# Routing choices made four tiles at a time, with the expert bias table loaded early and two weight loads held back

## The chip, the cores and the metric

The kernel runs on the 8 cores of one Trainium2 chip. Each core takes two of the sixteen sequences and shares nothing with the others. The metric is device microseconds of the slowest core, and the times shown are medians of several executions. "Engines" are TensorE (PE, matmuls), VectorE (DVE), ScalarE (ACT), GpSimd (POOL, which here only issues transfers) and SyncE (SP, which issues transfers too).

## What is computed

One transformer layer with adaptive norms. `x` is 16 sequences of 2048 tokens of 1024 values; all of it is float32 in memory.

```python
sa, ca, ga, sb, cb, gb = silu(c) @ wmod                 # one row of each for a sequence
ga, gb = sign(ga) * max(|ga|, 0.25), sign(gb) * max(|gb|, 0.25)
h = layernorm(x) * (1 + ca) + sa
x = x + ga * (attention(h, Wq, Wk, Wv) @ Wo + bo)       # softmax over 16 x 16 heads, summed over tokens
h = layernorm(x) * (1 + cb) + sb
scores = max(h @ gate_W + gate_b, 1e-4)                 # 8 experts
p = softmax(scores); top two experts of each token; w = max(p, 0.1), made to sum to 1 over the two
x = x + gb * sum over the two experts e of w[e] * (h @ expert_W[e] + expert_b[e]) / 2
```

## The kernel before

**Tiles and sequences.** A sequence is 16 tiles of 128 tokens (`NT` = 16); a core has 32 (`NU`). The first part (to 350 us) builds the attention of both sequences. Two parts matter here.

**The output phase** (about 358 to 616 us) runs over tiles 0 to 31. In iteration `a`, TensorE does the output projection of tile `a` (`output`, L620, with the bias row at L623), in most iterations a part of the second sequence's values (`values`, L602), the transposes of tile `a-2` (`turn2`, L635) and the gate logits of tile `a-3` (`gate`, L649: eight small matmuls into eight columns of a PSUM bank, `psG` for the first sequence, `psC` for the second). VectorE's `out_tile(i)` adds the projection to the `x` tile (L959), does the two last steps of the norm of the tile before (`out_factors`) and the statistics of this one (L966 to L970). ScalarE takes the square root (L1294), writes the normed tile `h2b` (L1302), copies the transposes to `h2T` (L1311) and the values to `SCR` (L1287). SyncE loads `x` tiles into three buffers (`out_load`, L1478), stores the sum (`x1_store`, L1489) and the normed tile to a scratch in memory (`h2_store`, L1495). The output projection of tile `i` waits for VectorE's add of tile `i-2`.

**The routing** of a sequence is VectorE's, put into the same loop by hand: `choose(0)` after tile 18, `weigh(0)` after 19, `place(0)` after 20, two `onehot` steps after each of the tiles 21 to 24, `finish(0)` after 26. `choose(n)` is ten instructions over all 16 tiles at once, from the gate logits to the mask `M` of the two best experts (L995 to L1016, five of them on 16 x 8 x 8 = 1024 elements a partition). ScalarE does the exponentials of its differences (`gate_exps`, L1315). TensorE's `ranks(n)` (L656, L657, before output projection 20) needs the mask, and `table(n, c)` (L664, iterations 22 to 25) needs the one-hot rows. `finish` leaves the index table `idx`. The second sequence's `choose(1)` stands after the loop, and its other steps lie between the first expert blocks.

**The expert phase** runs over 78 blocks of 128 gathered rows, 39 of each sequence (`NJ`), in the order `ORDER`: seven blocks of the first sequence (`LEAD`), then both in turn. For a block, POOL gathers the rows (`gather`, L1387), TensorE transposes them (`turn3`, L697), ScalarE copies them with scale and shift into `hgT` (L1366), TensorE multiplies with the expert's weights (L717) and adds the bias with a row of the table `ball8` (L723), VectorE weighs the result into one of six buffers (`combine`, L1156), and POOL scatters it with an add to the output (`scatter`, L1401); a scatter waits until the one before of its sequence has landed. `expert(0)` waits for the table (`d_bex`), and blocks up to 7 of the first sequence for their expert's weights (`d_ex`).

**POOL's order.** One list, all on one software queue: weights of experts 0 to 3 early; when output projection 16 is done, the weights of expert 4 (L1373); the gathers of the first seven blocks, which wait for `finish(0)`; the weights of expert 5; when the values are done, those of expert 6; when output projection 30 is done, the table (`ball8`, L1443, two transfers of 8 KB) and the weights of expert 7; then the scatters, with the further gathers between them.

**Memory.** `ball8` lies in the expert phase's scratch, `spare` is an unused place of the same size, and the routing's own arrays lie in 16 KB for each sequence: the first sequence's over `H1T` of the second (free once half of the values are made), the second's over `WO` (free after the last output projection).

## Time and profile before

| what | us |
|---|---|
| median of 3 runs | 1032.85 (1031.24 to 1131.62) |
| the profiled execution | 1026.54 |
| its span on the slowest core, 5 | 1025.0 |
| spans of the eight cores | 1017.8 to 1025.0 |
| TensorE busy on core 5 | 852.2 |
| VectorE busy on core 5 | 442.2 |
| ScalarE busy on core 5 | 475.9 |
| POOL busy on core 5 | 219.9 |

All rows are of one execution. The span runs from the first to the last instruction of a core; the execution's own time is 1.5 us more. Times in the rows are from the span's start.

### The profile page before, as it was taken

The numbers are of one execution on the slowest core, as the hardware profiler recorded it, in microseconds if no ns is written. First come the engines' busy times: TensorE is split into PE (matmuls) and PEld (weight loads), VectorE is DVE, ScalarE is ACT, GpSimd is POOL, SyncE is SP. The second block draws the span as 40 slices with busy tenths as digits, with TensorE's granted clock in tenths as the row PEclk, the third lists the DMA queues.
The fourth block names the chain that finished last, engine by engine and source line by source line (L and its number), as shares of the span: only waits on it lengthen the run. The fifth ranks groups of instructions, "written<-read, shape, count | busy, mean of one in ns | idle before, by whom it ended". The sixth has DMA issues, their size and how long they took to land.

```text
span 1025.0 us, 16775 instructions; the slowest of 8 cores (1017.8 to 1025.0 us)
## 1 busy us (share of the span) xinstructions
PE 852.2 (83%) x5264; PEld 418.3 (41%) x5264; DVE 442.2 (43%) x763; ACT 475.9 (46%) x1022; POOL 219.9 (21%) x183
## 2 busy tenths in 40 slices
PE   3544588898999898999789934869999999998994
PEld 1112244455544443444345422434444444443441
DVE  1468958841232634443776424723333232332321
ACT  3112234442326634556544434426666665665662
POOL 0100000000000000000000400136554556564553
PEclk9767799999999999999889976979999999998997
DMA  8895372378677399668554899549988989898988
GB/s 254 209 230 147 121 165 87 102 130 142 100 116 117 55 189 267 192 191 198 181 180 155 232 232 151 84 84 183 178 156 156 178 166 189 165 181 159 183 156 125
DMA packets 58777, 166.27 MB, mean 162 GB/s; under 512 B 7668, under 2 KB 7684, under 8 KB 58696
## 3 DMA queue, kind: packets, MB, share of 16 engines
q0 software_dynamic: 35616, 95.14, 55.2%
q1 hardware_dynamic: 23080, 70.06, 21.1%
q8 instruction: 50, 0.82, 0.3%
q14 instruction: 31, 0.25, 0.1%
HBM read 131.32 MB, written 67.64 MB: 194 GB/s over the span
## 4 chain that ended last, share of the span: by engine, by line
PE 38%; DMA 36%; issue 10%; DVE 8%; ACT 4%; SPq 2%; POOL 1%; another core or an unknown queue 1%; DVEq 0%; POOLq 0%; ACTq 0%
DMA out<-ysb,idx 25%; PE psC L540 6%; DMA ball<-ball 4%; PE psB L620 4%; PE psC L602 4%; PE psA L602 3%; PE psA L717 3%; DMA xo<-x 2%; PE psB L602 2%; PE psA L620 2%; PE psA L473 2%; DMA WM<-wmod 2%; DMA xb<-x 2%; PE psB L717 2%; DVE lnst L872 2%
## 5 line engine op out<-in xcount | busy, mean ns | idle before, releaser
L1401 POOL DMA_INDIRECT out<-ysb,idx x78 | 124.3, 1594 | 205.9 <-DMA out<-ysb,idx 121.3
L717 PE MATMUL psA<-EXP,hgT 128*128 x624 | 147.0, 390 | 11.8 <-DMA ball<-ball 9.4
L1366 ACT ACTIVATE hgT<-psC,shift,scale 128x128 bf16<-128x128 bf16 x312 | 113.2, 468 | 82.2 <-PE psC L697 77.9
L1366 ACT ACTIVATE hgT<-psT,shift,scale 128x128 bf16<-128x128 bf16 x312 | 113.3, 470 | 80.5 <-PE psT L697 72.7
L717 PE MATMUL psB<-EXP,hgT 128*128 x624 | 146.8, 390 | 1.7 <-ACT hgT L1366 1.0
L1156 DVE SCALAR_TENSOR_TENSOR ysb<-psB,wsl,gb 128x1024 f32<-128x1024 f32 x39 | 50.0, 1283 | 131.8 <-PE psB L723 113.0
L1156 DVE SCALAR_TENSOR_TENSOR ysb<-psA,wsl,gb 128x1024 f32<-128x1024 f32 x39 | 50.1, 1284 | 126.8 <-PE psA L723 105.5
L1387 POOL DMA_INDIRECT hg<-h2scr,idx x78 | 76.8, 984 | 129.4 <-issue 128.6
L717 PEld LDWEIGHTS psA<-EXP,hgT 128*128 128x128 bf16 x624 | 61.0, 100 | 81.6 <-issue 21.0
L717 PEld LDWEIGHTS psB<-EXP,hgT 128*128 128x128 bf16 x624 | 61.0, 100 | 70.9 <-issue 9.9
L1287 ACT ACTIVATE SCR<-psC 64x256 bf16<-64x256 f32 (+1 forms) x88 | 41.8, 475 | 49.2 <-PE psC L602 48.4
L540 PE MATMUL psC<-WK,G 128*128 128x512 bf16 x256 | 63.3, 392 | 0.4 <-DVE shiftb L830 0.4
L463 PE MATMUL psT<-id,HR 128*128 128x128 bf16 x256 | 21.6, 233 | 46.6 <-DVE lnst L887 31.8
L602 PE MATMUL psC<-H1T,WVP 128*128 128x512 bf16 x256 | 59.1, 380 | 0.0
L1233 ACT ACTIVATE lnst<-lnst 128x1 f32<-128x1 f32 x32 | 6.4, 200 | 90.4 <-DVE lnst L876 90.4
L959 DVE TENSOR_TENSOR xo<-xo,psA 128x1024 f32<-128x1024 f32 x16 | 19.5, 1220 | 64.1 <-PE psA L623 41.6
L635 PE MATMUL psT<-id,h2b 128*128 128x128 bf16 x256 | 20.4, 225 | 31.7 <-ACT h2T L1311 31.3
L872 DVE BATCH_NORM_STATS2 lnst<-xb 128x6 f32<-128x512 f32 x64 | 40.9, 681 | 10.2 <-DMA xb<-x 10.2
L1373 POOL DMA_DIRECT2D EXP<-expw x8 | 7.2, 899 | 177.4 <-PE psB L623 109.1
L895 DVE SCALAR_TENSOR_TENSOR HR<-t,lnst,sarep 128x1024 bf16<-128x1024 f32 x32 | 41.1, 1285 | 9.3 <-PE psA L473 4.9
L1238 ACT ACTIVATE H1T<-psT 128x1024 bf16<-128x1024 bf16 x32 | 32.5, 1017 | 20.3 <-PE psT L463 20.3
L966 DVE BATCH_NORM_STATS2 lnst<-xo 128x6 f32<-128x512 f32 x64 | 41.2, 685 | 0.1
(225 smaller groups left out, 1200.3 us busy)
## 6 DMA issues: line engine op xcount, KB each, us to landing
xb<-x SPq DMA_DIRECT2D x32, 512.0 KB, 3.5
xo<-x SPq DMA_DIRECT2D x32, 512.0 KB, 4.1
EXP<-expw POOLq DMA_DIRECT2D x8, 2048.0 KB, 31.9
out<-xo SPq DMA_DIRECT2D x32, 512.0 KB, 4.9
WM<-wmod SPq DMA_DIRECT2D x16, 512.0 KB, 18.2
h2scr<-h2b SPq DMA_DIRECT2D x32, 256.0 KB, 5.0
WMB<-wmod POOLq DMA_DIRECT2D x2, 2048.0 KB, 21.0
WM<-wmod POOLq DMA_DIRECT2D x2, 2048.0 KB, 23.2
```

The source lines that it names most:

```text
L540: t.matmul(ps, G[:, j, 128 * i:128 * i + 128], halves(WK[:, j, :])[h], start=(j == 0), stop=False)
L602: m = t.matmul(halves(ps)[p if q is None else 1], WVP[n][:, k, 128 * c:128 * c + 128], H1T[n][h][:, k, 512 * p:512 * p + 512], start=(k == ...
L620: t.matmul(halves(ps)[h], SCR[:, a, m8, :], WOG[n][:, m8, 512 * h:512 * h + 512], start=(m8 == 0), stop=False)
L717: t.matmul(halves(y)[h], hgT[i % 3][:, k, :], pieces[w][0], start=(k == 0), stop=False)
L872: v.bn_stats(c[:, 6 * h:6 * h + 6], halves(x)[h]).then_inc(v_ln, 1)
L895: v.scalar_tensor_tensor(HR[:, u, :], t1, c[:, 15:16], sarep[n], ALU.mult, ALU.add).then_inc(v_ln, 2)
L966: v.bn_stats(c[:, 6 * h:6 * h + 6], halves(x)[h]).then_inc(v_x1, 1)
L1156: v.scalar_tensor_tensor(ysb[i % NYS], psAB[i % 2], wsl[n][:, j:j + 1], gb2[n], ALU.mult, ALU.mult).then_inc(v_y, 1)
L1287: m = s.activation(SCR[64 * jl:64 * jl + 64, 2 * c + po, :, g0:g0 + gn], src[:, jl, :, :], AF.Copy)
L1366: m = s.activation(hgT[i % 3][:, k, :], psH[i % 2][:, 128 * k:128 * k + 128], AF.Identity, bias=shift[:, k, n:n + 1], scale=scale[:, k, n: ...
L1387: g.indirect_dma_start(hg[i % NHG], None, h2scr[n], bass.IndirectOffsetOnAxis(idx[n][:, j:j + 1], 0)).then_inc(d_hg[i % NHG], 16)
L1401: g.indirect_dma_start(dout[n], bass.IndirectOffsetOnAxis(idx[n][:, j:j + 1], 0), ysb[i % NYS], None, compute_op=ALU.add).then_inc(d_y[n], 16)
```

## The change

- `choose(n)` becomes `choose(n, p)`, on four tiles each: 256 elements instead of 1024. Pieces of the first sequence run after tiles 6, 10, 14 and 18, the first three of the second after 22, 26 and 30, and its last one after the loop. They count in a semaphore of their own, `v_ch`, ten to a piece.
- Before gates 4, 8 and 12 of a sequence, TensorE waits until the first instruction of the piece before has read the bank of the logits.
- The arrays that the pieces write move to the place of `garep`, which is free by then, shared by both sequences. The waits for the memory of the other arrays go from `choose` to `weigh`.
- `finish(0)` runs after tile 25 instead of 26.
- `ball8` takes the place of `spare`, where the bias of the first sequence's output projection lies until tile 15, and loads when output projection 16 is done, ahead of the weights of expert 4.
- The weights of expert 6 also wait for output projection 30; those of expert 7 follow at once.

```diff
+CHOOSE_AT = {4 * p + 6 + (NT if n else 0): (n, p) for n in range(2) for p in range(4 - n)}
...
-RT_D, RT_M, RT_WT, RT_POS, RT_E, RT_OH, RT = 4, 10, 31, 37, 42, 42, 77
+RT_E, RT_OH, RT = 32, 32, 67
+CH = 10
...
-    ball8 = at("ball8", [64, HID], BF16, SC + 26624)
...
-    spare = place_at("spare", [128, HID], BF16)
+    ball8 = place_at("ball8", [64, HID], BF16)
...
-            self.off = off
+            self.off = RE + 18432
...
+            if u and u % 4 == 0:
+                t.wait_ge(v_ch, 4 * CH * n + CH * (u // 4 - 1) + 1)
...
         def ranks(n):
-            t.wait_ge(v_rt, RT * n + RT_M)
+            t.wait_ge(v_ch, 4 * CH * (n + 1))
...
-        def choose(n):
+        def choose(n, p):
+            b = 4 * CH * n + CH * p
+            r = RTS[n]
+            us = slice(4 * p, 4 * p + 4)
+            S, P, K, M, m = r.S[:, us, :], r.P[:, us, :], r.K[:, us, :], r.M[:, us, :], r.m[:, us]
+            A4, B4 = [q.rearrange("p (u e f) -> p u e f", u=4, e=NEXP) for q in r.C]
+            v.wait_ge(t_g, NT * n + 4 * p + 4)
...
+            v.tensor_tensor(A4, bc(S, 2, U88), bc(S, 3, U88), ALU.is_gt).then_inc(v_ch, 1)
+            v.tensor_tensor(B4, bc(S, 2, U88), bc(S, 3, U88), ALU.is_ge).then_inc(v_ch, 1)
...
         def weigh(n):
...
             if n == 0:
                 v.wait_ge(t_v, V_HALF0)
             else:
                 v.wait_ge(t_o, NU)
+            v.wait_ge(v_ch, 4 * CH * (n + 1))
...
             out_tile(i)
-            if i == 18:
-                choose(0)
+            if i in CHOOSE_AT:
+                choose(*CHOOSE_AT[i])
...
-            if i == 26:
+            if i == 25:
                 finish(0)
         out_factors(NU - 1)
-        choose(1)
+        choose(1, 3)
...
         def gate_exps(n):
-            s.wait_ge(v_rt, RT * n + RT_D)
+            s.wait_ge(v_ch, 4 * CH * n + 3 * CH + 4)
...
         g.wait_ge(t_o, NT)
+        for h in range(2):
+            g.dma_start(halves(ball8)[h][32 * h:32 * h + NEXP, :],
+                        halves(dball)[h]).then_inc(d_bex, 16)
         load_expert(4)
         for i in range(LEAD):
             gather(i)
         load_expert(5)
         g.wait_ge(t_v, NV)
+        g.wait_ge(t_o, NU - 2)
         load_expert(6)
-        g.wait_ge(t_o, NT + 14)
-        for h in range(2):
-            g.dma_start(halves(ball8)[h][32 * h:32 * h + NEXP, :],
-                        halves(dball)[h]).then_inc(d_bex, 16)
         load_expert(7)
```

## Rows read from the trace of the kernel before

**Rows 1.** The page's first line: span of the slowest core, and of all cores.

```profile
span 1025.0 us, 16775 instructions; the slowest of 8 cores (1017.8 to 1025.0 us)
```

**Rows 2.** The page's chain that ended last, by line.

```profile
DMA out<-ysb,idx 25%; PE psC L540 6%; DMA ball<-ball 4%; PE psB L620 4%; PE psC L602 4%; PE psA L602 3%; PE psA L717 3%; DMA xo<-x 2%; PE psB L602 2%; PE psA L620 2%; PE psA L473 2%; DMA WM<-wmod 2%; DMA xb<-x 2%; PE psB L717 2%; DVE lnst L872 2%
```

**Rows 3.** Stretch 690 to 1015: PE, PEld, DVE, ACT, POOL busy, clock, DMA, GB/s.

```profile
690.00:1015.00 325.00, 310.40 (x1820) 143.94 (x1818) 91.17 (x71) 200.38 (x552) 179.15 (x139) 0.98 0.93 169
```

**Rows 4.** Timeline, VectorE: ends of `choose(0)`: start, us, engine, line, out<-in.

```profile
496.29 0.29 DVE L995 TENSOR_TENSOR rS<-psG,gbm 128x128 f32<-128x128 f32 x1
...
504.05 0.23 DVE L1016 TENSOR_SCALAR rM<-rK 128x128 bf16<-128x128 f32 x1
```

**Rows 5.** Timeline, TensorE, core 5: around the mask; idle time before in brackets.

```profile
491.46 3.61 PE L620 MATMUL psB<-WO,SCR 128*128 128x512 bf16 x16
...
504.43 0.27 PE L656 MATMUL psG<-rM,trib 128*128 128x128 bf16 x1 [4.72 <-DVE rM L1016]
...
504.66 5.41 PE L620 MATMUL psA<-WO,SCR 128*128 128x512 bf16 x16
```

**Rows 6.** Timeline, first expert block: ScalarE's tile and TensorE on cores 5, 1, 7.

```profile
620.00 2.90 ACT L1366 ACTIVATE hgT<-psT,shift,scale 128x128 bf16<-128x128 bf16 x8 [3.93 <-PE psT L697]
...
630.05 5.85 PE L717 MATMUL psA<-EXP,hgT 128*128 x16 [9.35 <-DMA ball<-ball]
...
629.55 5.06 PE L717 MATMUL psA<-EXP,hgT 128*128 x16 [12.88 <-DMA ball<-ball]
...
626.36 6.42 PE L717 MATMUL psA<-EXP,hgT 128*128 x16 [7.38 <-DMA ball<-ball]
```

**Rows 7.** Groups by line and shape, VectorE, 490 to 530 us: busy us, mean ns.

```profile
L1008 DVE TENSOR_TENSOR rB<-rB,consts 128x1024 f32<-128x1024 f32 x1 | 1.2, 1225 | 0.1
...
L1044 DVE TENSOR_TENSOR rQQ<-rQ,rW 128x256 f32<-128x256 f32 x1 | 0.4, 424 | 0.1
...
L1095 DVE TENSOR_TENSOR spos<-slot,sj 128x32 f32<-128x32 f32 x1 | 0.2, 191 | 0.1
```

**Rows 8.** Timeline, core 5: adds of tiles 11 and 15, ScalarE behind its copies.

```profile
437.44 1.22 DVE L959 TENSOR_TENSOR xo<-xo,psB 128x1024 f32<-128x1024 f32 x1 [1.83 <-PE psB L623]
...
443.40 0.20 ACT L1294 ACTIVATE lnst<-lnst 128x1 f32<-128x1 f32 x1
...
466.65 1.22 DVE L959 TENSOR_TENSOR xo<-xo,psB 128x1024 f32<-128x1024 f32 x1 [4.55 <-PE psB L623]
```

**Rows 9.** Timeline, POOL, core 5: first gather, load 6, table, fifth scatter, gather 7.

```profile
567.62 1.05 POOL L1387 DMA_INDIRECT hg<-h2scr,idx  x1 [99.73 <-issue]
...
578.85 0.91 POOL L1373 DMA_DIRECT2D EXP<-expw  x1 [1.85 <-remote]
586.05 1.07 POOL L1443 DMA_DIRECT2D ball<-ball  x2 [6.29 <-PE psB L623]
...
667.39 1.54 POOL L1401 DMA_INDIRECT out<-ysb,idx  x1 [5.79 <-DMA out<-ysb,idx]
678.12 1.03 POOL L1387 DMA_INDIRECT hg<-h2scr,idx  x1 [9.19 <-issue]
```

**Rows 10.** Timeline: last adds and last x load on core 5, then two adds on core 0.

```profile
585.64 1.22 DVE L959 TENSOR_TENSOR xo<-xo,psB 128x1024 f32<-128x1024 f32 x1 [3.93 <-PE psB L623]
...
590.73 0.33 SPq L1478 DMA_DIRECT2D xo<-x  x1
...
603.61 1.22 DVE L959 TENSOR_TENSOR xo<-xo,psB 128x1024 f32<-128x1024 f32 x1 [7.03 <-DMA xo<-x]
...
572.84 1.22 DVE L959 TENSOR_TENSOR xo<-xo,psA 128x1024 f32<-128x1024 f32 x1 [2.82 <-PE psA L623]
...
579.10 1.22 DVE L959 TENSOR_TENSOR xo<-xo,psB 128x1024 f32<-128x1024 f32 x1 [2.82 <-PE psB L623]
```

**Rows 11.** DMA issues of 578 to 580 us and of 613 to 616: KB, us to landing.

```profile
EXP<-expw POOLq DMA_DIRECT2D x1, 2048.0 KB, 49.8
...
gb<-modscr SPq DMA_DIRECT2D x2, 256.0 KB, 14.4
```

More of the change, by code:

```diff
@@ L232, in __init__ @@
         def __init__(self, n, off):
-            self.off = off
+            self.off = RE + 18432
             def own(name, shape, dtype=F32):
                 a = at(f"{name}{n}", shape, dtype, self.off)
-                self.off += int(np.prod(shape[1:])) * 4
+                self.off += int(np.prod(shape[1:])) * (2 if dtype == BF16 else 4)
                 return a
-            self.S, self.P, self.W, self.K, self.R = [
-                own("r" + c, [128, NT, NEXP]) for c in "SPWKR"]
+            self.S, self.P, self.K = [own("r" + c, [128, NT, NEXP]) for c in "SPK"]
             self.M = own("rM", [128, NT, NEXP], BF16)
+            self.C = [own(f"rC{i}_", [128, 4 * NEXP * NEXP]) for i in range(2)]
+            self.m = own("rm", [128, NT])
+            self.n = own("rn", [128, NT])
+            assert self.off <= RE + 22528
+            self.off = off
+            self.W, self.R = [own("r" + c, [128, NT, NEXP]) for c in "WR"]
             self.B = [own(f"rB{i}_", [128, NT * NEXP * NEXP]) for i in range(2)]
@@ L244, in __init__ @@
             self.Q2 = own("rQQ", [128, 2, NT, NEXP])
-            self.m = own("rm", [128, NT])
-            self.n = own("rn", [128, NT])
             self.wk = own("wpick", [128, 2 * NT])
@@ L357, in build_program @@
     v_nm = sem("v_nm")
+    v_ch = sem("v_ch")
     v_rt = sem("v_rt")
@@ L981, in dve, with weigh @@
         U8 = [128, NT, NEXP]
-        U88 = [128, NT, NEXP, NEXP]
-        def choose(n):
+        U84 = [128, 4, NEXP]
+        U88 = [128, 4, NEXP, NEXP]
+        def choose(n, p):
[5 more added lines that the diff above has]
+            v.wait_ge(t_g, NT * n + 4 * p + 4)
+            if n == 0 and p == 0:
+                v.wait_ge(d_cst2, 4 * 16)
+            v.tensor_tensor(S, psL[n].rearrange("p (u e) -> p u e", u=NT)[:, us, :],
+                            bc(gbm[n], 1, U84), ALU.add).then_inc(v_ch, 1)
+            v.wait_ge(v_ch, b + 1)
+            v.tensor_scalar_max(S, S, GATE_EPS).then_inc(v_ch, 1)
+            v.wait_ge(v_ch, b + 2)
+            v.reduce_max(m, S, axis=AX.X).then_inc(v_ch, 1)
+            v.wait_ge(v_ch, b + 3)
+            v.tensor_tensor(P, S, bc(m, 2, U84), ALU.subtract).then_inc(v_ch, 1)
+            v.tensor_tensor(A4, bc(S, 2, U88), bc(S, 3, U88), ALU.is_gt).then_inc(v_ch, 1)
+            v.tensor_tensor(B4, bc(S, 2, U88), bc(S, 3, U88), ALU.is_ge).then_inc(v_ch, 1)
+            v.wait_ge(v_ch, b + 6)
+            v.tensor_tensor(r.C[1].rearrange("p (u g) -> p u g", u=4),
+                            r.C[1].rearrange("p (u g) -> p u g", u=4),
+                            bc(cc(C_TRI, 64), 1, [128, 4, 64]), ALU.mult).then_inc(v_ch, 1)
+            v.wait_ge(v_ch, b + 7)
+            v.tensor_tensor(r.C[0], r.C[0], r.C[1], ALU.max).then_inc(v_ch, 1)
+            v.wait_ge(v_ch, b + 8)
+            v.reduce_sum(K, A4, axis=AX.X).then_inc(v_ch, 1)
+            v.wait_ge(v_ch, b + 9)
+            v.tensor_scalar(M, K, 1.5, None, ALU.is_lt).then_inc(v_ch, 1)
+        def weigh(n):
             b = RT * n
             r = RTS[n]
-            A4, B4 = [q.rearrange("p (u e f) -> p u e f", u=NT, e=NEXP) for q in r.B]
-            v.wait_ge(t_g, NT * (n + 1))
             if n == 0:
-                v.wait_ge(d_cst2, 4 * 16)
                 v.wait_ge(t_v, V_HALF0)
@@ L1012, in choose @@
-            v.tensor_tensor(r.B[0], r.B[0], r.B[1], ALU.max).then_inc(v_rt, 1)
-            v.wait_ge(v_rt, b + 8)
-            v.reduce_sum(r.K, A4, axis=AX.X).then_inc(v_rt, 1)
-            v.wait_ge(v_rt, b + 9)
-            v.tensor_scalar(r.M, r.K, 1.5, None, ALU.is_lt).then_inc(v_rt, 1)
-        def weigh(n):
-            b = RT * n
-            r = RTS[n]
-            v.wait_ge(v_rt, b + RT_M)
+            v.wait_ge(v_ch, 4 * CH * (n + 1))
             v.wait_ge(s_gx, n + 1)
             v.reduce_sum(r.m, r.P, axis=AX.X).then_inc(v_rt, 1)
-            v.wait_ge(v_rt, b + 11)
+            v.wait_ge(v_rt, b + 1)
@@ L1060, in place @@
                                  ALU.mult, ALU.add).then_inc(v_rt, 1)
-            v.wait_ge(v_rt, b + 24)
+            v.wait_ge(v_rt, b + 14)
             v.tensor_tensor(r.T, r.I, r.T, ALU.subtract).then_inc(v_rt, 1)
```

64 lines of the change are left out of this document (24 added, 40 removed).

## The prediction

> **What bounds the kernel now.** I read the spans first: the cores stand within 0.7% of each other, and core 5 is the slowest at 1025.0 us [rows 1]. Then the page's chain: its largest part is the scatter-adds of the expert phase, and the one load of the bias table, two transfers of 8 KB, holds 4% of the span [rows 2]. Then the table by stretch: from 690 us on, TensorE is busy 310.4 of 325 us with the DMA engines busy 0.93 [rows 3]. So the last 325 us run on two things that the diff doesn't touch (78 blocks of matmuls, and per sequence one scatter after the other), and the change can only move the time at which that stretch begins. What it can save lies in two holes of TensorE. In the first, VectorE does the ten instructions of `choose(0)` in one go from 496.29 to 504.28, and TensorE stands 4.72 us until the last of them, the mask, is written [rows 4, 5]. In the second, at the first expert block, TensorE stands 9.35 us until the bias table lands [rows 6].
>
> **Choosing in pieces, the price of one.** Five of the ten instructions work on 1024 elements at 1.225 us. On a quarter, 256 elements, a product takes 0.424 us, and the five, two comparisons, a product, a maximum and a sum, took the same 1.22 each on 1024: 5 x 0.80 = 4.0 us less [rows 7]. The five small ones fall from some 0.29 us (128 elements) to 0.19 (32 elements): 0.5 less [rows 4, 7]. So a piece is 8.0 - 4.5 = 3.5 us, between 3.3 (small ones at 0.15) and 4.0 (a gap more at each wait). Four pieces are 14 us where one choice was 8.0: VectorE does 12 us more in all, and the question is where.
>
> **Where the pieces lie.** At tiles 6, 10 and 14, VectorE stands idle 1.83 us ahead of the add of the odd tile that follows, and 4.55 us once values are made for every tile [rows 8]. A piece comes behind the even tile, so it pushes the odd tile's add by 3.5 - 1.83 = 1.7 us. What follows it is ScalarE's norm of the even tile, and that is held anyway until its four copies of the values are done, at 443.40 in the pattern shown against a VectorE that would have delivered at some 440.5 [rows 8]. TensorE needs the add two tiles later. Cost 0; without that cover 1.7 us each. The new wait of TensorE ahead of gates 4, 8 and 12 of a sequence is for the first instruction of a piece that VectorE reached a tile earlier: 0, and if it did wait, the next output projection, queued behind it, would be late by as much.
>
> **At tile 18** only the last piece is left: the mask is there 4.5 us earlier and VectorE's row of work, which runs without a gap from there through `weigh`, `place` and the first one-hots, moves by 4.5. TensorE's hole of 4.72 goes almost wholly. Behind it the output projection took 5.41 us instead of the 3.61 of the one before, at the lower of the two clock levels in part [rows 5]; those 1.8 us I don't count, since VectorE's row is then the later one. The second sequence's first piece, at tile 22, puts 3.5 us back into that same row; table matmuls wait for the one-hots behind it. Bounds: 8.0 - 7.0 = 1.0 gained, and 4.5 + 1.8 = 6.3. I take 4.0, near the hole's 4.72, since of the second piece only the part beyond the tables' own 2 us per tile is paid.
>
> **The hand-over one tile earlier.** `finish(0)` moves from tile 26 to 25. Its table needs the last table matmul of that tile, which is there. So the seven gathers, and load 5 right behind them in POOL's order, go out some 8 us earlier in the tile order, 12 in time: 555 instead of 567.62 [rows 9]. The x loads of the last tiles share the DMA engines with them. The last x load went out at 590.73 and VectorE could add at 603.61, 12.9 us; the add two tiles before was at 585.64, so two tiles took 18.0 us, 9.0 for a tile where core 0 a little earlier shows 6.26, with VectorE waiting for TensorE [rows 10]. With loads 5 and 6 beginning more than a tile earlier, one tile more goes at this pace: 2.7 us lost. Bounds: nothing lost, or three tiles, 8.2; and below nothing, if the queue is emptied before the last x loads, 8.2 gained for two tiles at the free pace. I take +2.7.
>
> **Loads 6 and 7, and the table.** Load 6 now waits for output projection 30, as load 7 and the table did: 586 instead of 578.85 [rows 9]. It took 49.8 us to land, at 628.7 [rows 11], and the table, issued at 586.6, was waited for until 630.05: eight more microseconds of lead made load 6 land only one microsecond before the table, so it was the queue, with load 5 at its head, that set both. Seven microseconds later it still finds load 5 in front, so its landing hardly moves, and it has six blocks (some 4.6 us each, 71 of them in the 325 us) before block 6 can ask for it. Cost 0, gain 0; the bounds are those of the x loads above. The wait stops POOL in front of nothing else: loads 6, 7 and the first scatter are what is queued behind it. The table's two transfers go ahead of load 4 instead, 1.1 us of POOL's issue, at a time when POOL is idle before and behind; load 4 is a hundred microseconds early. What was 43 us of queue for it is now no wait at all.
>
> **The second hole.** With the table long there, the first expert block waits for what is late next: ScalarE's first transposed tile, ready at 620.00 + 2.90 = 622.90. TensorE started at 630.05, so 7.15 us go [rows 6]. The wait was 12.88 us on core 1 and 7.38 on core 7, so by the same step 10.7 and 5.2: these are the bounds, and I take core 5's, as the slowest core sets the time. Late next after that is `gb2`, for the first combine: issued from 613 us on and 14.4 us on its way [rows 11], so 628 to 629, against the 622.9 + 6.3 = 629.2 at which it will be wanted; covered by a hair. The second sequence's last piece is 3.5 us instead of 8, but it ran while TensorE waited, and wasn't late: 0.
>
> **Does it arrive at the end?** The gather of the second sequence's first block goes out at 678.12, behind VectorE's last routing step, and from there to the end the kernel runs on matmuls and scatters. POOL has it queued behind the fifth scatter, issued at 667.39 for 1.54 us [rows 9]: 9 us of room, so a shift of 7 to 9 passes. I let it pass whole.
>
> **Sum,** against the profiled execution (span 1025.0, time 1026.54): -4.0 + 2.7 - 7.15 = -8.4 us, 1018.1. The median of the runs shown, 1032.85, stands 6.3 us above the profiled one; taken from that, 1024.4. A measurement of this kernel tells about 2%, 21 us, from no change.
>
> **Rivals.**
> - *Crowded DMA.* The early gathers and load 5 slow three tiles' x loads, not one: +8.2 in place of +2.7, 1029.9. For it: the 12.9 us of the last x load. Against it: on core 0, whose gathers ran from 565 us on, the adds at 572.84 and 579.10 waited for TensorE and not for x. The Trainium skill says in "DMA: Bandwidth & Descriptors", section "Queues, rings and completion order", that each DMA engine goes round the queues that have work, a packet from each; the 12.9 us [rows 10] agree with a share and not with a precedence, and by the rule each further tile under weights costs the 2.7 us of this rival.
> - *All of it.* The clock's 1.8 us and the larger wait come back too, and the x loads don't suffer: -6.3 - 10.7 = -17.0, 1015.9. For it: core 1 did wait 12.88 us for the table. Against: a core with more wait has only the shift that scatter four leaves, 9 us.
> - *VectorE becomes the bound* (the other side). The pieces inside the loop, seven of 3.5 us, come out in the open since each now waits for gates of its own tile and pushes the add behind it; the one of 8.0 goes. 24.5 - 8.0 - 7.15 = +9.4, 1042.2. It decides once a piece with its wait is longer than VectorE's idle time ahead of the adds, 4.55 us where values are made for every tile [rows 8]; at 3.5 it is not. The Trainium skill speaks for this one: "VectorE: DVE Perf Modes", section "The TRN2 errata", says that every instruction pays a fixed cost and many small tiles pay it many times; [rows 7] agree (a quarter of the elements takes 0.35 of the time). By its measured form, (N + 151) / 0.96 ns, four products of 256 cost 1.70 us for one of 1.22, which is an estimate and within what I count.
>
> **How the numbers follow.** Forecast 0.52, crowded DMA 0.18, all of it 0.18, VectorE bound 0.08; 0.04 for other things. The forecast's own range is 1020 to 1030 (the terms' inner bounds). To hold 8 in 10 I reach to both middle rivals with a margin for another chip, 1013 to 1034. More than 2% faster (under 1012) takes the whole of the second rival and more: 0.06. More than 2% slower (over 1053) takes the third with its price doubled: 0.03. Within: 0.91.
>
> **What would show it.** Right: no TensorE wait on the table, first expert block within 0.5 us of ScalarE's first tile; a piece at 3.3 to 4.0 us; the wait for the mask under 1 us; first gather near 555 and load 6 landing within 5 us of 629; gather of block 7 some 8 us earlier; the last 325 us unchanged in length. Wrong: a TensorE wait for `v_ch` at gates 4, 8, 12; x loads late from tile 27 on; the first expert block now waiting for something else; the stretch from gather 7 to the end longer than before, by scatters that start under load 7.

## The result, and the profile after

The changed kernel takes 1025.76 us, the median of 21 runs (1018.81 to 1064.2), and the kernel before 1030.35 us, of 21 runs on the same chips (1024.86 to 1131.62). The ratio of the two is 0.9951 with a 95% interval of 0.9931 to 0.9971: 5 us faster, 3 to 7, well inside the 2% that counts as a difference here, yet clear of zero. The longest times of both kernels are of executions in which the cores of one die ran at a lower clock, and the ratio leaves those out. The profiled execution has a span of 1022.4 us on its slowest core, core 6; before it was 1025.0 [rows 1].

The page's first line, and the chain that ended last, by line:

```profile
span 1022.4 us, 16888 instructions; the slowest of 8 cores (1010.9 to 1022.4 us)
...
DMA out<-ysb,idx 21%; PE psC L546 6%; PE psC L608 4%; PE psA L725 4%; PE psB L626 3%; DMA xo<-x 3%; PE psB L725 3%; PE psA L608 3%; PE psB L608 2%; DMA xb<-x 2%; PE psA L479 2%; DMA WM<-wmod 2%; PE psA L626 2%; DVE lnst L880 2%; PE psG L672 1%
```

`DMA ball<-ball`, 4% of the span in [rows 2], is gone from the chain, and the loads of `x` have risen from 2% to 3%. Now the places of the prediction, one after the other. VectorE on core 5, the piece behind tile 18, its first and last instruction and the next add:

```profile
499.69 0.19 DVE L1002 TENSOR_TENSOR rS<-psG,gbm 128x32 f32<-128x32 f32 x1
...
501.53 0.42 DVE L1013 TENSOR_TENSOR rC<-rC,consts 128x256 f32<-128x256 f32 x1
...
503.11 0.18 DVE L1021 TENSOR_SCALAR rM<-rK 128x32 bf16<-128x32 f32 x1
503.28 1.22 DVE L967 TENSOR_TENSOR xo<-xo,psB 128x1024 f32<-128x1024 f32 x1
```

From 499.69 to the next add at 503.28 are 3.6 us; the choice in one go took 8.0 [rows 4]. TensorE on core 5 at the same place, and at the transposes ahead of output projection 23:

```profile
503.44 0.22 PE L664 MATMUL psG<-rM,trib 128*128 128x128 bf16 x1 [0.19 <-DVE rM L1021]
503.67 3.61 PE L626 MATMUL psA<-WO,SCR 128*128 128x512 bf16 x16
...
527.87 0.61 PE L641 MATMUL psT<-id,h2b 128*128 128x128 bf16 x8 [4.01 <-ACT h2T L1320]
...
531.40 5.89 PE L626 MATMUL psB<-WO,SCR 128*128 128x512 bf16 x16
```

The wait for the mask is 0.19 us instead of 4.72, and the output projection behind it keeps to 3.61 us instead of 5.41 [rows 5]. But three tiles on TensorE stands 4.01 us behind ScalarE, and the output projection that follows takes 5.89 us. The granted clock of the two (the third column from the right) says why they differ, on the same core:

```profile
531.40:537.20 5.80, 5.80 (x17) 2.07 (x16) 4.57 (x16) 2.46 (x3) 0.00 (x0) 0.60 0.65 195
503.70:507.20 3.50, 3.50 (x17) 1.44 (x16) 2.78 (x8) 1.70 (x4) 0.00 (x0) 1.00 0.84 317
```

At output projection 20 it is the upper level, 2.4 GHz, throughout; at 23, behind a hole, it is for the most part the lower, 1.2 GHz (0.60 of full speed on average). The hole at 23 is not new. The kernel before at the same place, core 5 and then core 0:

```profile
528.46 0.74 PE L635 MATMUL psT<-id,h2b 128*128 128x128 bf16 x8 [3.74 <-ACT h2T L1311]
...
532.73 5.05 PE L620 MATMUL psB<-WO,SCR 128*128 128x512 bf16 x16
...
529.49 0.61 PE L635 MATMUL psT<-id,h2b 128*128 128x128 bf16 x8 [2.73 <-ACT h2T L1311]
...
531.96 3.62 PE L620 MATMUL psB<-WO,SCR 128*128 128x512 bf16 x16
```

Before, output projection 23 took 3.62 us on cores 0, 1 and 6 and 4.4 to 5.1 on the other five; after, it takes 4.4 to 5.9 on all eight, behind a hole of 4.0 us on each. Nor did output projection 20 become fast everywhere: on cores 0, 1 and 3 of the changed kernel it took 5.30 us.

POOL on core 5, the first gather, load 5, and loads 6 and 7 in one row of the view:

```profile
559.93 1.05 POOL L1396 DMA_INDIRECT hg<-h2scr,idx  x1 [87.43 <-issue]
...
568.31 0.99 POOL L1382 DMA_DIRECT2D EXP<-expw  x1
587.00 1.81 POOL L1382 DMA_DIRECT2D EXP<-expw  x2 [17.70 <-PE psB L629]
```

The gathers are 7.7 us earlier by the clock than in [rows 9], with core 5 some three microseconds late in its whole output phase this time. VectorE on core 5, the adds of the last three tiles:

```profile
588.63 1.22 DVE L967 TENSOR_TENSOR xo<-xo,psB 128x1024 f32<-128x1024 f32 x1 [7.69 <-DMA xo<-x]
...
598.24 1.22 DVE L967 TENSOR_TENSOR xo<-xo,psA 128x1024 f32<-128x1024 f32 x1 [6.17 <-DMA xo<-x]
...
608.55 1.22 DVE L967 TENSOR_TENSOR xo<-xo,psB 128x1024 f32<-128x1024 f32 x1 [3.32 <-DMA xo<-x]
```

Three adds in a row wait for `x`, at 9.6 and 10.3 us a tile. Before, on this core, the first of the three waited for TensorE and the other two for `x` [rows 10]; the one that those rows leave out:

```profile
593.15 1.22 DVE L959 TENSOR_TENSOR xo<-xo,psA 128x1024 f32<-128x1024 f32 x1 [4.08 <-DMA xo<-x]
```

DMA issues on core 5 between 587 and 589 (KB, us from issue to landing, the mean of the two):

```profile
EXP<-expw POOLq DMA_DIRECT2D x2, 2048.0 KB, 38.9
```

Load 6 takes 31.9 us and load 7 45.9: they land at 619 and 634. At the first expert block, ScalarE and then TensorE on core 5:

```profile
625.77 2.90 ACT L1375 ACTIVATE hgT<-psT,shift,scale 128x128 bf16<-128x128 bf16 x8 [3.91 <-PE psT L705]
```

```profile
629.29 6.41 PE L725 MATMUL psA<-EXP,hgT 128*128 x16 [2.82 <-ACT hgT L1375]
```

The tile is ready at 628.67 and TensorE starts 0.62 us later, on ScalarE and no longer on the table [rows 6]. The last stretch on core 5, in the columns of [rows 3], is as busy as it was:

```profile
690.00:1015.00 325.00, 308.16 (x1821) 143.27 (x1819) 91.16 (x71) 200.37 (x552) 178.48 (x138) 0.98 0.94 170
```

**One core and one execution hide shifts of this size.** Core 5 was 3.3 us later than before at its very first add of the output phase, which no edit touches. So every profile of this study was reduced in one way: for each core, the distances between VectorE's adds of the tiles (a0 is the add of tile 0), the first gather, the first expert matmul (exp0), the issues of the first and the fifth scatter (sc0, sc4), that of gather 7 (g7) and the end; then the mean over the eight cores. The first table has stretches, in us; "tail" is a26 to a31, and "tail to exp0" the stretch from a31 to the first expert block.

```
kernel                  a18-a23  a26-gather0   tail   tail to exp0  sc0-sc4  sc4-g7
before                    44.1       5.1       39.7       27.3        29.3     8.5
after                     42.1      -2.1       43.5       20.5        29.4     9.4
e1_table_only             44.9       5.1       40.0       20.2        35.5     4.1
e2_pieces_only            42.1       9.0       41.0       29.0        28.9     9.2
e3_finish_26              42.1       9.0       39.6       20.7        37.1     2.5
e4_load6_early            42.1      -2.1       44.1       20.4        29.3     9.1
e5_load5_at_30            42.1      -2.1       35.7       20.9        38.6     2.4
e6_load5_at_32            42.1      -2.1       32.9       18.3        47.7     1.8
e7_second_whole           41.3      -2.1       42.5       20.3        30.2     8.9
e8_second_whole_26        41.7       5.1       39.8       20.0        35.1     4.4
e9_late5_whole            40.9      -2.1       36.5       21.3        38.5     1.8
e10_late5_gather_first    41.9      -2.1       35.9       21.3        41.5    -2.9
e11_gather_first          42.1      -2.1       44.0       20.4        41.2    -2.6
e12_load5_at_28           41.3      -2.1       42.5       20.6        41.1    -2.6
```

The second has times from a0, and for the last two columns the end worked out from g7 or from sc4 (read below):

```
kernel                   exp0    sc4     g7     end    g7+346  sc4+348.5
before                  265.3  302.9  311.5  657.8     657.5    651.4
after                   258.8  297.1  306.4  650.5     652.4    645.6
e1_table_only           259.3  303.6  307.8  654.3     653.8    652.1
e2_pieces_only          267.0  304.4  313.6  662.8     659.6    652.9
e3_finish_26            256.2  301.7  304.1  651.6     650.1    650.2
e4_load6_early          260.4  298.3  307.3  654.7     653.3    646.8
e5_load5_at_30          252.1  299.4  301.9  647.8     647.9    647.9
e6_load5_at_32          247.7  303.9  305.7  652.5     651.7    652.4
e7_second_whole         258.6  297.4  306.3  652.3     652.3    645.9
e8_second_whole_26      256.2  299.8  304.2  650.3     650.2    648.3
e9_late5_whole          254.0  301.1  302.9  651.2     648.9    649.6
e10_late5_gather_first  254.1  304.1  301.2  654.3     647.2    652.6
e11_gather_first        260.7  310.4  307.8  659.8     653.8    658.9
e12_load5_at_28         258.6  308.1  305.5  655.7     651.5    656.6
```

Between before and after: 1.1 us gained up to tile 18, 2.0 from there to tile 23, 0.5 to tile 26, 3.8 lost in the tail, 6.8 gained at the table, 6.5 in all at exp0, 5.1 at gather 7 and 7.3 at the end. The 1.1 us up to tile 18 are scatter: the eleven other kernels with the pieces, whose code is the same up to there, take 129.7 to 131.6 us from a0 to a18, the changed one 128.9, and the kernel before 130.0. The timed 5 us and the profiles' 7 agree within that; single profiles scatter by some two or three microseconds, so the timed ratios carry the verdicts and the stretches the causes.

### The profile page after: what moved, and what is told of

Read it like the earlier page. It is cut to its first block, busy times and chain, and to the rows that moved or that the text cites. A ratio compares the mean times of both kernels' runs of the same rounds, so it can differ in the third digit from the quotient of the medians.

```text
span 1022.4 us, 16888 instructions; the slowest of 8 cores (1010.9 to 1022.4 us)
## 1 busy us (share of the span) xinstructions
PE 859.2 (84%) x5264; PEld 421.0 (41%) x5264; DVE 450.7 (44%) x823; ACT 474.9 (46%) x1022; POOL 219.5 (21%) x183
## 4 chain that ended last, share of the span: by engine, by line
PE 41%; DMA 32%; issue 10%; DVE 9%; ACT 5%; SPq 2%; POOL 1%; another core or an unknown queue 0%; DVEq 0%; POOLq 0%; ACTq 0%
DMA out<-ysb,idx 21%; PE psC L546 6%; PE psC L608 4%; PE psA L725 4%; PE psB L626 3%; DMA xo<-x 3%; PE psB L725 3%; PE psA L608 3%; PE psB L608 2%; DMA xb<-x 2%; PE psA L479 2%; DMA WM<-wmod 2%; PE psA L626 2%; DVE lnst L880 2%; PE psG L672 1%
## 5 line engine op out<-in xcount | busy, mean ns | idle before, releaser
L1296 ACT ACTIVATE SCR<-psC 64x256 bf16<-64x256 f32 (+1 forms) x88 | 41.7, 474 | 49.2 <-PE psC L608 44.5
L880 DVE BATCH_NORM_STATS2 lnst<-xb 128x6 f32<-128x512 f32 x64 | 40.9, 681 | 12.1 <-DMA xb<-x 12.1
L967 DVE TENSOR_TENSOR xo<-xo,psA 128x1024 f32<-128x1024 f32 x16 | 19.5, 1221 | 55.2 <-PE psA L629 38.6
L1247 ACT ACTIVATE H1T<-psT 128x1024 bf16<-128x1024 bf16 x32 | 32.5, 1016 | 20.3 <-PE psT L469 20.3
L1277 ACT ACTIVATE tsb<-psC 128x512 bf16<-128x512 f32 x32 | 19.1, 597 | 48.3 <-PE psC L548 47.0
```

The lines of the kernel that those rows point to most:

```text
L880: v.bn_stats(c[:, 6 * h:6 * h + 6], halves(x)[h]).then_inc(v_ln, 1)
L1296: m = s.activation(SCR[64 * jl:64 * jl + 64, 2 * c + po, :, g0:g0 + gn], src[:, jl, :, :], AF.Copy)
```

## The experiments

Two theories stood at the start. **Mine:** the parts add up, 7 us gained by the table, 3.5 by the pieces, and 4 lost in the tail to the gathers and load 5, which meet the `x` loads a tile earlier. **Its rivals:** the tail loses to load 6 or to the gathers; or the pieces carry the gain; or the order of the scatters sets the end and the first block's start hardly matters.

**Undo the pieces: the table alone.** The kernel before, with

```diff
-    ball8 = at("ball8", [64, HID], BF16, SC + 26624)
...
-    spare = place_at("spare", [128, HID], BF16)
+    ball8 = place_at("ball8", [64, HID], BF16)
...
         g.wait_ge(t_o, NT)
+        for h in range(2):
+            g.dma_start(halves(ball8)[h][32 * h:32 * h + NEXP, :],
+                        halves(dball)[h]).then_inc(d_bex, 16)
         load_expert(4)
```

and the two transfers gone from their old place.

> The kernel before, with one part of the change: the bias table lies in the free place and loads ahead of the weights of expert 4. Theory (the three parts add up: table -7, pieces -3.5, crowded x loads +4): the wait of 7 to 13 us at the first expert block goes, the output phase stays, ratio to before 0.993 (-7 us, -5 to -9). Rival (the gain of the table is taken back later by the scatters or by the weights still in the queue): first expert block 7 us earlier but the gather of block 7 and the end not, ratio 0.998 to 1.000.

Measured: 0.9942 (0.9916 to 0.9968), 1026.62 us; here and below the ratio is to the kernel before, timed beside it. The wait for the table is gone: a31 to exp0 is 20.2 us for 27.3. By the timing this one move is worth as much as the whole change, though its profile ends 3.8 us later than the changed kernel's. And there is something in it that I had not reckoned with. POOL on core 0 of this kernel, the first two scatters, the fifth, and gather 7:

```profile
633.67 1.67 POOL L1400 DMA_INDIRECT out<-ysb,idx  x1 [48.28 <-issue]
649.36 1.58 POOL L1400 DMA_INDIRECT out<-ysb,idx  x1 [14.02 <-DMA out<-ysb,idx]
...
672.33 1.54 POOL L1400 DMA_INDIRECT out<-ysb,idx  x1 [5.54 <-DMA out<-ysb,idx]
674.17 1.03 POOL L1386 DMA_INDIRECT hg<-h2scr,idx  x1 [0.30 <-issue]
```

The second scatter waits 14.02 us for the first, where a scatter in [rows 9] waits 5.79: the first one lands late, behind weights that are still on the way in the same queue (load 7, out at 584.52, took 61.5 us and landed at 646.0). The wait that the table gave back is in part paid here, and gather 7 comes straight behind the fifth scatter. The changed kernel on core 0, same places:

```profile
629.11 1.68 POOL L1410 DMA_INDIRECT out<-ysb,idx  x1 [48.91 <-issue]
636.83 1.58 POOL L1410 DMA_INDIRECT out<-ysb,idx  x1 [6.04 <-DMA out<-ysb,idx]
...
658.34 1.54 POOL L1410 DMA_INDIRECT out<-ysb,idx  x1 [5.46 <-DVE ysb L1165]
665.86 1.03 POOL L1396 DMA_INDIRECT hg<-h2scr,idx  x1 [5.98 <-issue]
```

Here load 7 landed at 633.4, 4.3 us behind the issue of the first scatter, and the second scatter could go 7.7 us behind the first; gather 7 has room behind the fifth. The Trainium skill says in "DMA: Bandwidth & Descriptors", section "Two DMAs through the same engine are not ordered", that descriptors of one queue of an engine start in order but overlap, so that only a completion semaphore orders two transfers. The rows agree with the start in order: 14.02 us behind weights, against 6.04 where they were nearly through.

**The pieces alone.** The changed kernel with the choice in pieces, but `finish(0)` at tile 26, and the table and loads 6 and 7 where they were.

```diff
-            if i == 25:
+            if i == 26:
                 finish(0)
...
         g.wait_ge(t_v, NV)
-        g.wait_ge(t_o, NU - 2)
         load_expert(6)
+        g.wait_ge(t_o, NT + 14)
+        for h in range(2):
+            g.dma_start(halves(ball8)[h][32 * h:32 * h + NEXP, :],
+                        halves(dball)[h]).then_inc(d_bex, 16)
         load_expert(7)
```

> The kernel before, with the pieces alone: choices four tiles at a time, finish after tile 26, table and weights 6 and 7 where they were. Theory: the add of tile 19 comes 5 us earlier relative to tile 0, that of tile 26 some 3.5, and the table's place in the queue moves along, so -3.5 us, ratio 0.9965. Rival (the pieces themselves cost what the tail lost, through VectorE at tile 26): the add of tile 27 is late by over 2 us, all of it is gone by tile 31, ratio 1.000 or more.

Measured: 1.0000 (0.9974 to 1.0026), 1033.32 us, the rival's case and not mine. The two microseconds at tiles 18 to 23 are there (42.1), and they buy nothing. The reason starts at tile 26. VectorE does the second sequence's piece ahead of `finish(0)`, so the first gather goes out 9.0 us behind a26, not 5.1; gathers, load 5 and the table's queue follow later; the tail takes 1.3 us more and the stretch to exp0, with its wait for the table, 1.7. VectorE on core 1 of this kernel, start of the piece and of the last step of `finish`, and TensorE's first expert block:

```profile
566.18 0.19 DVE L1002 TENSOR_TENSOR rS<-psC,gbm 128x32 f32<-128x32 f32 x1
...
570.55 0.19 DVE L1148 COPY wsl<-psG 128x39 f32<-128x39 f32 x1
```

```profile
633.97 5.33 PE L725 MATMUL psA<-EXP,hgT 128*128 x16 [14.74 <-DMA ball<-ball]
```

The piece stands between 566.18 and the copy at 570.55, and TensorE waited 14.74 us for the table where core 1 waited 12.88 before [rows 6]. So with pieces in the loop a `finish(0)` left at 26 is late by 4 us, and its move to 25 cures that. With the table early the cure isn't needed, as the next run shows.

**The hand-over back at 26, the rest as changed.** Only `if i == 25` becomes `if i == 26`.

> The changed kernel with one thing undone: the index table is finished after tile 26 again, so gathers and weights 5 go out a tile later. Theory (the tail lost 4 us because gathers and weights 5 share the DMA engines with the x loads of one more tile): the adds of tiles 27 to 31 come back by 2 to 4 us, and the whole is 2 to 4 us faster than the changed kernel, ratio to before 0.991 to 0.993. Rival (the tail's loss is VectorE's piece or the weights of expert 6): like the changed kernel, 0.995.

Measured: 0.9943 (0.992 to 0.9966), 1025.82 us, the changed kernel's time. The tail is back at 39.6 us, so what the tail lost is the early hand-over's doing, and exp0 comes 2.6 us earlier. Yet of the 2 to 4 us that I expected nothing arrives. POOL on core 0:

```profile
623.27 1.68 POOL L1410 DMA_INDIRECT out<-ysb,idx  x1 [45.33 <-issue]
641.22 1.58 POOL L1410 DMA_INDIRECT out<-ysb,idx  x1 [16.27 <-DMA out<-ysb,idx]
...
662.98 1.54 POOL L1410 DMA_INDIRECT out<-ysb,idx  x1 [5.75 <-DMA out<-ysb,idx]
664.83 1.03 POOL L1396 DMA_INDIRECT hg<-h2scr,idx  x1 [0.30 <-issue]
```

The first scatter goes out 5.8 us earlier than in the changed kernel and the fifth 4.6 us later: 16.27 us of waiting behind weights. What is taken from the `x` loads is given to the scatters.

**Load 6 early again.** In the changed kernel, `load_expert(6)` ahead of the wait for output projection 30.

> The changed kernel with one thing undone: the weights of expert 6 are issued when the values are done, not after output projection 30. Theory (it stands in the queue behind weights 5 either way): same as the changed kernel within 1 us, ratio 0.995, its landing within 3 us. Rival (the wait spares the x loads of the last two tiles): slower than the changed kernel by 3 us or more, 0.998, adds of tiles 30 and 31 later.

Measured: 0.9958 (0.9937 to 0.9978), 1027.75 us. Tail 44.1 us, exp0 and scatters as in the changed kernel. DMA issues on core 5, 570 to 582 us:

```profile
EXP<-expw POOLq DMA_DIRECT2D x2, 2048.0 KB, 43.9
```

The last two loads, issued one by one and earlier, take 43.9 us on the mean where they took 38.9. The rival that load 6 crowds the tail falls; the price of zero for its delay holds.

**Load 5 late, at output projection 30 or at 32.** In the changed kernel:

```diff
-        load_expert(5)
         g.wait_ge(t_v, NV)
         g.wait_ge(t_o, NU - 2)
+        load_expert(5)
         load_expert(6)
```

and for the second kernel `NU` in place of `NU - 2`.

> The changed kernel, with the weights of expert 5 held back behind output projection 30 too, together with 6 and 7; the seven gathers stay early. Theory (weights in the queue slow the x loads of tiles 28 to 31; and weights still in the queue hold back the first scatters, which hold gather 7): from the add of tile 26 to that of 31 37 us or less instead of 43.6, first expert block 4 to 7 us earlier, but the five first scatters take 37 us or more instead of 29, so that gather 7 comes at best as early as in the changed kernel; ratio to before 0.993 to 0.998. Rival 1 (only the x loads count): all of it arrives, ratio 0.989. Rival 2 (the gathers crowd, not the weights): the tail stays at 43 us.

> As the one before, but all three weights wait for the last output projection. Theory: the tail from the add of tile 26 to 31 falls to 33 to 36 us, and the weights then reach into the first expert blocks: scatters 0 to 4 later still, gather 7 later than in the changed kernel by 2 to 8 us, ratio 0.998 to 1.004. Rival (scatters don't stand behind weights): gather 7 earlier by what the tail gives, ratio 0.987.

Measured: 0.9925 (0.9898 to 0.9952), 1023.5 us, and 0.9936 (0.9909 to 0.9963), 1027.15 us. The gathers go out as early as in the changed kernel, and the tail is 35.7 and 32.9 us for its 43.5: the tail's loss is load 5's, and the seven gathers cost it nothing that shows. VectorE on core 0 with load 5 at 30, the last three adds:

```profile
588.40 1.22 DVE L967 TENSOR_TENSOR xo<-xo,psB 128x1024 f32<-128x1024 f32 x1 [5.58 <-PE psB L629]
...
592.93 1.22 DVE L967 TENSOR_TENSOR xo<-xo,psA 128x1024 f32<-128x1024 f32 x1 [1.10 <-PE psA L629]
...
603.50 1.22 DVE L967 TENSOR_TENSOR xo<-xo,psB 128x1024 f32<-128x1024 f32 x1 [3.59 <-DMA xo<-x]
```

Only the last waits for `x` any more, and the first two lie 4.5 us apart; the same two adds on core 0 of the changed kernel, at 581.07 and 591.35, both waited for `x` and lie 10.3 us apart. The first expert block comes 6.7 and 11.1 us earlier than in the changed kernel. But the five scatters stretch to 38.6 and 47.7 us, and in the profiles the end is 2.7 us earlier and 2.0 later than the changed kernel's. Neither kernel can be told from the changed one by its interval.

**The second sequence's choice in one go again.** The changed kernel, with `CHOOSE_AT = {4 * p + 6: (0, p) for p in range(4)}` and `choose(1)` on all 16 tiles after the loop; and the same with `finish(0)` at tile 26, since no piece stands ahead of it there.

> The changed kernel, with the second sequence's choice in one go after the loop again and only the first sequence's in pieces. Theory (its pieces at tiles 22 and 26 cost and gain nothing, as its choice lay beside TensorE's wait or ScalarE's first tiles anyway): from the add of tile 18 to that of 23, 39 to 40 us instead of 42.1; add of tile 27 earlier by up to 3; first expert block 2 to 3 us earlier than in the changed kernel, gather 7 too; ratio to before 0.992 to 0.993. Rival (the choice of 8 us after the loop is now late for the first combine): first expert block earlier, but the first combine and gather 7 not, ratio 0.995 to 0.997.

> As the one before, with the index table finished after tile 26: no piece stands ahead of it there. Theory (gathers 3.6 us earlier than with a piece ahead, x loads as little crowded as before the change): first gather 5 us after the add of tile 26 instead of 9, tail from 26 to 31 39.6 us, first expert block 5 us earlier than in the changed kernel, scatters 0 to 4 in 33 to 36 us; ratio 0.990 to 0.993. Rival (the scatters under the weights take all of it): 0.995.

Measured: 0.9925 (0.9899 to 0.9951), 1025.21 us, and 0.9931 (0.9905 to 0.9958), 1024.58 us. From a18 to a23 are 41.3 and 41.7 us, where I expected 39 to 40; with the three kernels below, five without the piece at tile 22 have 40.9 to 41.9 us, 41.4 on the mean, against 42.1 with it, so it costs 0.7 us. In the tail the pieces cost 1.0 by one profile, which is within the scatter, and they save nothing behind it: a31 to exp0 stays at 20.3. Without them the first gather at tile 26 is 5.1 us behind a26, as before the change. By the intervals both are the changed kernel's equals.

**The two put together.** The second choice whole and load 5 at output projection 30.

> Weights of expert 5 behind output projection 30 and the second sequence's choice whole after the loop, together. Theory (the parts add up until gather 7 stands directly behind scatter 4): first expert block 252 us after the add of tile 0 or earlier, scatters 0 to 4 in 37 to 39 us, gather 7 within 2.6 us of scatter 4, at 301 to 302, so no better than with the late weights alone: ratio 0.991 to 0.993. Rival (the second sequence's pieces do cost something at the end): 0.989 to 0.990.

Measured: 0.9896 (0.9864 to 0.9927), 1023.73 us: the lowest ratio of the study, and its interval ends just below that of the changed kernel. Its profile, at 651.2 us, is no better than that with load 5 late alone (647.8), so the two stay unseparated. The ratio is the one my rival had named, the profile's exp0 of 254.0 is 2 us later than my theory had it: neither is confirmed.

**Gathers 7 and 8 ahead of the fifth scatter.** If gather 7 sets when the last stretch begins, and in these kernels it only stands in line behind a scatter, it should go first.

```diff
-        for i in range(LEAD - 2):
+        for i in range(LEAD - 3):
             scatter(i)
+        gather(LEAD)
+        gather(LEAD + 1)
+        scatter(LEAD - 3)
```

with the two gathers left out further down. This was put into the last kernel (load 5 late, second choice whole), into the changed kernel, and into the first of these again with load 5 at output projection 28 instead of 30.

> As the one before, and the gathers of blocks 7 and 8 stand ahead of the fifth scatter in POOL's order, not behind it. Theory (weights in the queue delay the first scatters, and they hold gather 7): gather 7 comes 46 to 47 us behind the first expert block, as where no weights are in the way, 2 to 4 us earlier than in the run before, and the end with it: ratio 0.988 to 0.990. Rival (the scatters' delay is taken up later in any order, as they follow one another to the end): gather 7 earlier, the end not, ratio as in the run before.

> The changed kernel with only the gathers of blocks 7 and 8 put ahead of the fifth scatter. Theory (there 9 us lie between scatter 4 and gather 7, so POOL is not what holds it): the same as the changed kernel within 1 us, ratio 0.995; the fifth scatter later by some 10 us at no cost. Rival (POOL's order matters by itself, through the fifth scatter): slower by 2 us or more, 0.997 or above.

> As the second of this group, with the weights of expert 5 behind output projection 28 and not 30. Theory (each tile of x loads under weights costs some 2 to 3 us, each microsecond of weights after the last x load costs nothing as long as gather 7 is not behind it): tail from the add of tile 26 to 31 of 38 to 40 us, first expert block 2 to 4 us later than there, ratio 0.990 to 0.993. Rival (late weights are what costs, and the tail is for free): faster than there, 0.987.

Measured: 0.994 (0.9913 to 0.9966), 1026.46 us; 1.0003 (0.9986 to 1.0019), 1033.79 us; 0.9998 (0.9974 to 1.0021), 1033.28 us. My theory fell here. In the first, against the same kernel without the reorder, gather 7 is out 1.7 us earlier and the end 3 us later: from gather 7 to the end are 353 us, where the kernels with the old order have 344 to 349. In the second I expected no cost, and all of the change's gain is gone. POOL on core 0 of it:

```profile
653.30 1.54 POOL L1410 DMA_INDIRECT out<-ysb,idx  x1 [5.50 <-DMA out<-ysb,idx]
669.65 1.03 POOL L1396 DMA_INDIRECT hg<-h2scr,idx  x1 [14.81 <-DVE wsl L1148]
670.99 0.98 POOL L1396 DMA_INDIRECT hg<-h2scr,idx  x1 [0.30 <-issue]
672.27 1.61 POOL L1410 DMA_INDIRECT out<-ysb,idx  x1 [0.30 <-issue]
```

POOL stands 14.81 us in front of gather 7, which waits for VectorE's routing, with the fifth scatter queued behind it: sc4 comes at 310.4 for 297.1, and the end at 659.8 for 650.5. In the third, output projection 28 was long done when the gathers were out: load 5 followed them within 0.34 us on core 0, as early as in the changed kernel, four adds in a row wait there for `x`, 3.89 to 6.52 us each, and the tail is 42.5 us. So this run says nothing on what a tile of delay for load 5 is worth; it repeats the one before.

**What holds for all fourteen.** The last stretch has two gates: the routing of the second sequence, which releases gather 7, and the first sequence's chain of scatters, each of which waits for the one before. The end is the later of g7 + 346 and sc4 + 348.5, two constants fitted to the second table; the largest miss is 3.2 us, in the kernel with the pieces alone. The kernels that pull the two apart are the three with gathers first: by g7 alone the sum misses by 4.2 to 7.1 us, by sc4 0.9 to 1.7. The chain of work that ended last says the same without a fit. Its piece behind the routing, on core 0 of the changed kernel and then of the one with the gathers first:

```profile
665.86 4.24 DMA hg<-h2scr,idx
```

```profile
672.27 7.36 DMA out<-ysb,idx
```

In the kernel before and in the changed one it runs through gather 7 on all eight cores, in the changed kernel with the gathers first through the fifth scatter on all eight.

## Why the total was right, and which steps were not

The likeliest case was the one that came: 1024.4 us forecast, 1025.76 measured. That the two lie 1.4 us apart is in part luck. The forecast started from 1032.85 us, a median of 3 runs, and the kernel before then measured 1030.35; of the change itself, -8.4 us were forecast and 5 timed (7.3 in the profiles), and a ratio of 0.992 lies outside the interval. The steps fared unequally.

- **The price of a piece, 3.5 us.** Measured 3.6. The pieces of the first sequence at tiles 6, 10 and 14 cost nothing: from the add of tile 0 to that of tile 14 are 95.2 us in both kernels. As worked out, they push the odd tile's add (by 2.2 us at tile 7 and 1.8 at 11, for 1.7), and the next add is back in its place. No gate of the first sequence, nor gates 4, 8 and 12 of the second, shows idle time behind a piece on cores 0, 5 and 6.
- **-4.0 at tile 18** was too large: 2.0 us from tile 18 to 23, 2.5 to tile 26. The wait fell as forecast, 4.72 to 0.19, the adds of tiles 19 to 22 came 4.5 to 4.1 us earlier, and the transposes ahead of output projection 23 still 4.1 (31.6 us behind the add of tile 18 for 35.7). From there to the add of tile 23 2.2 us were lost. The step that failed is "of the second piece only the part beyond the tables' own 2 us per tile is paid", with nothing set down for what TensorE does behind its hole at tile 23. The second piece costs 0.7 us. Of the 2.2, 1.7 are TensorE's own matmuls behind that hole (means over the cores): the table's 2.7 to 3.4 us, the output projection 4.4 to 5.3, the rest in the transposes. The lower clock behind the hole met five cores before and meets all eight now. One profile can move this by 0.8, as the table-alone kernel, with this loop as before, has 44.9 us from tile 18 to 23 for 44.1. That a hole of 4.0 us in place of 3.3 is what brings the lower clock to the other three cores is argued, not shown. The clock's 1.8 us at output projection 20, which I did not count, came back on five cores of eight.
- **+2.7 in the tail** was too small: +3.8. The mechanism was named rightly, weights against `x` loads. Between the two kernels without the second sequence's pieces the hand-over costs what was forecast, 2.7 us (42.5 for 39.8); between the two with them 3.9 (43.5 for 39.6). With load 5 late it is -4.0 against the kernel before instead, "below nothing" as the bounds had it, so the queue had been costing the kernel before as well. The bound itself was worked out wrongly: two tiles at the free pace of 6.26 us instead of 9.0 give 5.5, not 8.2. Of the crowded rival, at +8.2, not half came.
- **-7.15 at the table** measured -6.8, and the first block starts 0.62 us behind ScalarE's tile on core 5 (0.5 forecast). The table's two transfers ahead of load 4 cost nothing that the adds show.
- **Load 6 at no cost** holds, undone by itself. But "its landing hardly moves" does not: it lands at 619 on core 5, not at 629, and takes 31.9 us for its 49.8. It lands 21 to 22 us behind load 5 in both kernels, and load 5, issued 8 us earlier, now lands at 598 and not at 607. Nothing waited for it, so this cost nothing.
- **First gather near 555:** from a0 it moved by 10.7 us, not 12. The move had been put among the costs of the tail only; that pieces in the loop *need* it, since the piece at tile 26 would otherwise stand ahead of `finish(0)`, I did not see.
- **"A shift of 7 to 9 passes."** It passed but for 1.4 us: 5.1 at gather 7, where some 8 were forecast, for 6.5 at exp0, and 7.3 at the end. But the reason was too good. The 9 us of room behind the fifth scatter hold only if the scatters start clear of the weights: in the kernel with the table alone 4.1 are left, with the hand-over at 26 it is 2.5. Of what I listed as a sign against me, scatters that start under weights, six kernels (the table alone, the two with the hand-over at 26 and the table early, load 5 late in three) show that this is what limits the next step: their five scatters take 35.1 to 47.7 us for 29.4. That the fifth scatter is a gate of its own, whatever gather 7 does, was in neither the forecast nor a rival.
- **VectorE as the bound** did not come about. VectorE is busy 8.5 us more on the slowest core and the time is shorter.

So the total came out right with two of its terms off by one to two microseconds, in the same direction (both too favourable), while the profiles' 1.1 us before tile 18 are scatter. What the change bought is the table's seven microseconds. Its other parts about cancel: the table alone is timed at 0.9942, the whole at 0.9951, the pieces alone at 1.0000.

Open: on cores 4 to 7 VectorE stands idle for 4.5 to 6.0 us near the time of the first gathers, in both kernels, at tile 28 before and 27 after, and on most of them ScalarE too. VectorE on core 5 of the changed kernel, and ScalarE there:

```profile
570.41 0.19 DVE L1002 TENSOR_TENSOR rS<-psC,gbm 128x32 f32<-128x32 f32 x1 [4.93 <-remote]
```

```profile
570.40 1.02 ACT L1320 ACTIVATE h2T<-psT 128x1024 bf16<-128x1024 bf16 x1 [3.39 <-remote]
```

TensorE there stops for only 0.94 us and starts again at 570.25. What "remote" stands for the profile doesn't tell; no run was made for it, and its cause isn't known. Open too is which of the two best kernels, load 5 at output projection 30 with or without the second choice whole, is the better.

## What to carry to other kernels

A small transfer behind a big one on one queue costs the big one's time: two transfers of 8 KB held the first expert block for seven microseconds, and moving them to a quiet moment alone gave as much as the whole change. Before an early start is counted as a gain, ask what stands on the other side of the gate: here the weights could crowd the loads of the phase before or the scatters of the phase after, and a later load 5 moved the first block by 6.7 us and the end by at most 3. And where a stretch has two gates, work out both; a reorder that frees the one you look at can hold the other, as gathers put ahead of a scatter did: the end came 9 us later in the profiles, and the timing lost the change's whole 5.

## What the runs showed of the hardware

- Weights in front of it on the software queue stretch a scatter of 128 rows: the wait for the first one to land is 6.04 us when the last load lands 4.3 us behind its issue, 14.02 us at 12.3 us, 16.27 us at 14.6 us in the kernel with the hand-over at 26, and 23.83 us with three loads of 2 MB begun 28 us ahead of it. That last one, POOL on core 0 of the kernel with load 5 at 32:

```profile
594.17 2.77 POOL L1382 DMA_DIRECT2D EXP<-expw  x3 [27.31 <-PE psB L629]
621.86 1.68 POOL L1410 DMA_INDIRECT out<-ysb,idx  x1 [24.92 <-issue]
647.37 1.58 POOL L1410 DMA_INDIRECT out<-ysb,idx  x1 [23.83 <-DMA out<-ysb,idx]
```

- The same weights hold loads on another queue: on core 0 two adds that waited for `x` lie 10.3 us apart beside them, and 4.5 us apart with load 5 held back.
- Behind a hole TensorE's matmuls can take longer as well: on core 5 the output projection behind a wait of 4.72 us took 5.41 us [rows 5] and the one behind 4.01 us took 5.89, at a granted clock of 0.60, against 3.61 us at a clock of 1.00 where the wait was 0.19 us. The hole just ahead doesn't decide it alone: behind 2.73 us the same work took 3.62 us on core 0 of the kernel before. In the changed one, behind holes of 2.19 and then 0.19 us, it took 3.61 on core 5, and behind 1.73 and 0.19 it took 5.30 on core 0.
